# Two-layer graph attention on one core: four attention buffers turned in place through DRAM, four rotating PSUM banks, new order lists

### What is the reference?

```python
# layer 0, h = relu(layernorm(x)), 4 heads of 64
sim  = where(adj, (h @ Wq) (h @ Wk)^T * 64 ** -0.5, -max)
x    = x + softmax(sim) (h @ Wv) @ Wo + bo
# layer 1, g = relu(layernorm(x)), 8 heads of 64
m    = g @ map_w.T + map_b
cos  = unit(m) unit(m)^T * ~adj;  cos_adj = cos > 0.1
q, k = m @ q_w.T + q_b, m @ k_w.T + k_b
p    = softmax(where(adj, -1e10, q k^T / 8)) * keep
w    = cos_adj * p
Ax   = w (g @ gcn_map_w.T + gcn_map_b)
x    = x + relu(Ax @ gcn_W.T / (w.sum(-1) + 1))
```

### What does the change do?

Attention of layer 1 has four buffers, one a pair, in `att`; each is spilled to its own part of DRAM and read back turned into the same buffer, so `uT` is gone. The value product's result `oT1` and the step's output `rel` are placed in the same buffers too, one a pair. The value products and their transposes back take part in the rotation, which has four banks, 4 to 7. All order lists but SYNC are new; that of ScalarE is left out below.

```diff
     TENSOR = [
-        ("score", 0), "ht0a", "ht0b", ("k", 2), "qk0", "qk1", ("q", 2), ("cos", 0), "s0", "s1", ("score", 1), "qk2", "qk3",
-        ("vv", 0), "pt0", ("score", 2), ("cos", 1), "s2", "s3", "v0", "pt1", ("vv", 1), "pt2", "pt3", ("cos", 2), "av",
-        ("value", 0), ("cos", 3), "wo0", "wo1", ("k", 3), ("back", 0), ("q", 3), ("value", 1), "ht1a", "ht1b", ("back", 1),
-        ("score", 3), "m0", "m1", "m2", ("value", 2), "m3", "q0", ("back", 2), "ss", "q1", "k0", ("value", 3), "rt", "k1",
-        "bc0", "bc1", ("back", 3)
+        ("score", 0), "ht0a", "ht0b", ("q", 2), "qk0", "qk1", "qk2", ("score", 1), "s0", "s1", ("cos", 0), "qk3", ("k", 2),
+        ("k", 3), "pt0", "s2", "s3", ("score", 2), ("cos", 1), "v0", "pt1", ("q", 3), "pt2", "pt3", ("cos", 2), "av",
+        ("score", 3), ("cos", 3), "wo0", "wo1", ("vv", 0), ("vv", 1), "ht1a", "ht1b", ("value", 0), ("value", 1), "m0", "m1",
+        "m2", "m3", "q0", ("back", 0), ("back", 1), "ss", "q1", "k0", ("value", 2), ("value", 3), "rt", ("back", 2), "k1",
+        "bc1", "bc0", ("back", 3)
     ]
...
     VECTOR = [
-        "ht0a", "ht0b", ("score_a", 0), ("score_b", 0), ("k", 2), "qk0", "qk1", ("q", 2), "s0", "sum0", "s1", ("score_a", 1),
-        ("cos_a", 0), ("cos_b", 0), "qk2", ("score_b", 1), ("vv", 0), "qk3", ("flip_a", 0), ("flip_b", 0), "s2", "sum1", "s3",
-        "sum2", ("cos_a", 1), ("factor", 0), "v0", "sum3", ("cos_b", 1), ("flip_a", 1), ("flip_b", 1), ("score_a", 2),
-        ("vv", 1), ("score_b", 2), ("cos_a", 2), ("cos_b", 2), "av", ("flip_a", 2), "wo0", "wo1", ("flip_b", 2), ("back", 0),
-        ("factor", 1), "norm1", ("k", 3), ("q", 3), ("factor", 2), "ht1a", "ht1b", ("score_a", 3), ("score_b", 3), ("back", 1),
-        ("cos_a", 3), ("cos_b", 3), ("flip_a", 3), ("flip_b", 3), "stats0", "q0", "ss", ("factor", 3), ("back", 2), "q1",
-        "norm0", "k0", "rt", "bc0", "bc1", "k1", ("back", 3)
+        "ht0a", "ht0b", ("score_a", 0), ("q", 2), "qk0", ("score_b", 0), "qk1", "qk2", "s0", ("cos_a", 0), ("score_a", 1),
+        ("flip_a", 0), "sum0", "s1", ("score_b", 1), ("k", 2), "qk3", ("cos_b", 0), ("k", 3), "s2", ("cos_a", 1), "sum1", "s3",
+        ("flip_b", 0), ("factor", 0), "sum2", "sum3", ("cos_b", 1), "v0", ("score_a", 2), ("q", 3), ("score_b", 2),
+        ("flip_a", 1), ("cos_a", 2), ("cos_b", 2), "av", ("flip_b", 1), ("flip_a", 2), ("score_a", 3), "wo0", "wo1",
+        ("flip_b", 2), "norm1", ("vv", 0), ("score_b", 3), ("vv", 1), "ht1a", "ht1b", ("factor", 1), ("cos_a", 3),
+        ("cos_b", 3), ("flip_a", 3), ("flip_b", 3), "stats0", ("factor", 2), ("back", 0), "q0", "ss", ("factor", 3),
+        ("back", 1), "norm0", "q1", "k0", "rt", ("back", 2), "bc0", ("back", 3), "k1", "bc1"
     ]
     POOL = [
-        ("unit", 0), "mask0", ("unit", 1), "sum0", "mid", "sum1", "sum2", "sum3", "rstd1", ("back", 0), "m0", ("back", 1),
-        "m1", "m2", "m3", "rstd0", "pow", ("back", 2), "mask1", ("back", 3)
+        ("unit", 0), "mask0", "mid", "sum0", ("unit", 1), "sum1", "sum2", "sum3", "rstd1", "m0", "m1", "rstd0", "m2", "m3",
+        "pow", "mask1", ("back", 0), ("back", 1), ("back", 2), ("back", 3)
     ]
-    PBANKS = 3
+    PBANKS = 4
...
-    PRODUCTS = [s for s in TENSOR if isinstance(s, str) or s[0] in ("q", "k", "vv")]
+    PRODUCTS = [s for s in TENSOR if isinstance(s, str) or s[0] in ("q", "k", "vv", "value", "back")]
     OWN = [s for s in PRODUCTS if isinstance(s, str)]
-    LATER = [s for s in PRODUCTS if isinstance(s, tuple)]
+    LATER = [s for s in PRODUCTS if isinstance(s, tuple) and s[0] not in ("value", "back")]
     EARLY = [s for s in OWN if s[0] in "qk" and s[1].isdigit()]
-    bank_of = {s: 5 + k % PBANKS for k, s in enumerate(PRODUCTS)}
+    bank_of = {s: 4 + k % PBANKS for k, s in enumerate(PRODUCTS)}
...
-        att = sb("att", [128, 2, 4, 2, C, C, 32])
-        uT = sb("uT", [128, 2, C * N])
-        oT1 = sb("oT1", [128, N])
-
-        pick_f = uT[:, 0, :].rearrange("p (t m) -> p t m", m=128)
-        uT_blocks = uT[:, :, :].rearrange("p e n -> p (e n)").rearrange("p (r e c j f) -> p r e c j f", e=2, c=C, j=C, f=32)
-        gcn_rows = att[:, :, :, :, :, :, :].rearrange("p a b e c j f -> p (a b e c j f)").rearrange("p (h d) -> p h d", d=D)
-        map_raw = att[:, :, :, :, :, :, :].rearrange("p a b e c j f -> p (a b e c j f)").rearrange("p (h d) -> p h d", d=D)
-        rel = sb("rel", [128, C, 128])
+        att = sb("att", [128, PAIRS1, 4, 2, C, C, 32])
+        staged = att[:, 2, :, :, :, :, :].rearrange("p b e c j f -> p (b e c j f)").rearrange("p (e n) -> p e n", e=2)
+        oT1 = [att[:, p, 0, :, :, :, :].rearrange("p e c j f -> p (e c j f)") for p in range(PAIRS1)]
+        rel = [att[:, p, 1, :, :, :, :].rearrange("p e c j f -> p (e c j f)").rearrange("p (c d) -> p c d", c=C) for p in range(PAIRS1)]
...
-        v_bank = (bank[4], bank[4])
...
-                        sp.wait_ge(turned[(p + 2) % 4], BLOCK_MOVES * (a + (1 if p < 2 else 2)))
+                        sp.wait_ge(turned[p], BLOCK_MOVES * (a + 1))
                         sp.sem_inc(passed_sync, 1)
-                        sp.dma_start(scratch[p % 2, :, :, :, :], att[:, p % 2, :, :, :, :, :].rearrange("p b e c j f -> p b e (c j f)")).then_inc(spilled[p], 16)
+                        sp.dma_start(scratch[p, :, :, :, :], att[:, p, :, :, :, :, :].rearrange("p b e c j f -> p b e (c j f)")).then_inc(spilled[p], 16)
                     elif kind == "shift":
 
                         sp.wait_ge(spilled[p], 16 * (a + 2))
                         sp.sem_inc(passed_sync, 1)
-                        sp.wait_ge(uv_full, pairs(a, p))
-                        sp.sem_inc(passed_sync, 1)
                         for cols in range(4):
-                            sp.dma_start(uT_blocks[32 * cols:32 * cols + 32, :, :, :, :, :].rearrange("p r e c j f -> p r (e c j f)"),
-                                         scratch[p % 2, :, cols, :, :].rearrange("(r p) e x -> p r (e x)", p=32)).then_inc(turned[p], 16)
+                            sp.dma_start(att[32 * cols:32 * cols + 32, p, :, :, :, :, :].rearrange("p r e c j f -> p r (e c j f)"),
+                                         scratch[p, :, cols, :, :].rearrange("(r p) e x -> p r (e x)", p=32)).then_inc(turned[p], 16)
...
-                            dve.wait_ge(spilled[(p + 2) % 4], 16 * (a + (1 if p < 2 else 2)))
+                            dve.wait_ge(res_added, PAIRS1 * a + p + 1)
                             dve.sem_inc(passed_vector, 1)
                         for c in range(C):
-                            v_.tensor_tensor_reduce(out=att[:, p % 2, :, e, c, :, :].rearrange("p b j f -> p b (j f)"), in0=in_blocks(score_bank[e][:, c * N:c * N + N]), in1=in_blocks(mask1[:, c, :]),
+                            v_.tensor_tensor_reduce(out=att[:, p, :, e, c, :, :].rearrange("p b j f -> p b (j f)"), in0=in_blocks(score_bank[e][:, c * N:c * N + N]), in1=in_blocks(mask1[:, c, :]),
...
-                        dve.wait_ge(res_added, pairs(a, p))
-                        v_.scalar_tensor_tensor(rel[:, :, :].rearrange("p c (e d) -> p (c e) d", d=DH),
-                                                v_bank[1][:, 0:N].rearrange("p (x d) -> p x d", d=DH), 0.0,
+                        v_.scalar_tensor_tensor(rel[p].rearrange("p c (e d) -> p (c e) d", d=DH),
+                                                bank[bank_of[s]][:, 0:N].rearrange("p (x d) -> p x d", d=DH), 0.0,
...
-                    if a is not None:
+                    if a is not None and user[0] == "value":
+                        pe.wait_ge(oT1_ready, pairs(a - back, user[1]) + 1)
+                    elif a is not None and user[0] == "back":
+                        pe.wait_ge(rel_done, pairs(a - back, user[1]) + 1)
+                    elif a is not None:
                         pe.wait_ge(later_done, later_out_of_psum(a - back, user))
...
-                        pe.wait_ge(rel_done, pairs(a, p))
+                        empty(a, n, s)
                         if p == 0:
                             evicted(a, "vv", 1)
-                        values(v_bank[0][:, 0:N], v1, 2 * p, lambda e, jc: uT_blocks[:, :, e, :, jc, :].rearrange("p r c f -> p c r f")).then_inc(uv_full, 1)
+                        values(full[:, 0:N], v1, 2 * p, lambda e, jc: att[:, p, :, e, :, jc, :].rearrange("p r c f -> p c r f")).then_inc(uv_full, 1)
                     elif kind == "back":
                         pe.wait_ge(oT1_ready, pairs(a, p) + 1)
+                        empty(a, n, s)
                         for c in range(C):
-                            last = t_.transpose(v_bank[1][:, c * 128:c * 128 + 128], oT1[:, c * 128:c * 128 + 128], ident[:, :])
+                            last = t_.transpose(full[:, c * 128:c * 128 + 128], oT1[p][:, c * 128:c * 128 + 128], ident[:, :])
...
-    args.append(nc.dram_tensor("scratch", (2, 128, 4, 2, 128), F32, kind="Internal").ap())
```

(34 more changed lines are left out.)

### What does the profiler show before the change?

One profiled execution on the slowest core, in us unless ns is written; L12 is line 12 of the kernel. 1 busy time (PEld: TensorE's weight loads), 2 busy tenths in 40 slices (PEclk: granted clock), 3 DMA queues, 4 the chain that ended last, 5 costly groups with the idle time before them and its releaser, 6 DMA issues.

```text
span 3765.7 us, 101867 instructions
## 1 busy us (share of the span) xinstructions
PE 3665.0 (97%) x31020; PEld 3224.1 (86%) x31020; DVE 2723.6 (72%) x9432; ACT 1695.4 (45%) x5075; POOL 1357.2 (36%) x2069
## 2 busy tenths in 40 slices
PE   8999999999999999999999999999999999999997
PEld 5888888888888888888888888888888888888885
DVE  3777777777777777777777777777777777777765
ACT  2444444444444444444444444444444444444443
POOL 2333433433433333334334334334333333343331
PEclk9999999999999999999999999999999999999998
DMA  2223323233233233333232332322332333332323
GB/s 94 91 96 106 99 99 107 94 108 102 96 112 102 96 109 100 102 104 104 97 107 98 100 107 94 109 102 96 112 102 96 108 100 102 103 104 98 107 86 107
DMA packets 250601, 381.35 MB, mean 101 GB/s; under 512 B 41328, under 2 KB 173968, under 8 KB 250576
## 3 DMA queue, kind: packets, MB, share of 16 engines
q1 hardware_dynamic: 250304, 380.73, 30.4%
q0 software_dynamic: 272, 0.30, 0.0%
HBM read 179.61 MB, written 167.77 MB: 92 GB/s over the span
## 4 chain that ended last, share of the span: by engine, by line
PE 89%; DVE 5%; issue 4%; DMA 1%; DVEq 1%; POOL 0%; ACT 0%; SPq 0%; POOLq 0%; ACTq 0%
PE bank L949 35%; PE bank L957 19%; PE bank L973 14%; PE bank L981 8%; PE bank L942 7%; PE bank L1090 3%; DVE h L675 1%; DVE x_mid L824 1%; PE bank L1024 1%; PE bank L1102 1%; DVE rel L794 1%; PE bank L898 1%; PE bank L1096 1%; DVE mv L669 0%; DVE rec L785 0%
## 5 line engine op out<-in xcount | busy, mean ns | idle before, releaser
L605 ACT ACTIVATE att<-att,nmax 128x256 f32<-128x256 f32 x1024 | 508.1, 501 | 83.5 <-DVE nmax L760 83.5
L771 DVE SCALAR_TENSOR_TENSOR att<-bank,att 128x256 f32<-128x256 f32 x1024 | 404.9, 421 | 33.0 <-ACT att L605 18.3
L949 PE MATMUL bank<-gT,w_k 128*128 128x256 f32 x3072 | 417.2, 285 | 0.5 <-DVE k L841 0.5
L949 PE MATMUL bank<-gT,w_q 128*128 128x256 f32 x3072 | 414.6, 284 | 2.7 <-DVE w_k L698 1.4
L949 PEld LDWEIGHTS bank<-gT,w_map 128*128 128x128 f32 x3072 | 370.7, 188 | 34.3 <-issue 25.8
L949 PE MATMUL bank<-gT,w_map 128*128 128x256 f32 x3072 | 396.9, 285 | 1.1 <-DVE gT L801 1.1
L949 PE MATMUL bank<-hT,w_qkv 128*128 128x256 f32 x3072 | 392.6, 284 | 4.4 <-DVE hT L801 4.4
L949 PEld LDWEIGHTS bank<-gT,w_k 128*128 128x128 f32 x3072 | 386.7, 189 | 8.2 <-DVE k L841 0.7
L957 PE MATMUL bank<-w_v,gT 128*128 128x512 f32 x1536 | 385.2, 399 | 0.0
L949 PEld LDWEIGHTS bank<-hT,w_qkv 128*128 128x128 f32 x3072 | 373.2, 189 | 13.6 <-DVE w_o L689 4.8
L949 PEld LDWEIGHTS bank<-gT,w_q 128*128 128x128 f32 x3072 | 380.3, 189 | 3.7 <-DVE w_k L698 2.2
(11 more groups left out here) (136 smaller groups left out, 7042.9 us busy)
## 6 DMA issues: line engine op xcount, KB each, us to landing
scratch<-att SPq DMA_DIRECT2D x256, 512.0 KB, 2.6
uT<-scratch SPq DMA_DIRECT2D x1024, 128.0 KB, 3.0
x_in<-x SPq DMA_DIRECT2D x64, 512.0 KB, 3.7
x_res<-x_mid SPq DMA_DIRECT2D x64, 512.0 KB, 2.9
out<-x_res SPq DMA_DIRECT2D x64, 512.0 KB, 2.8
adj<-adj SPq DMA_DIRECT2D x64, 64.0 KB, 1.9
att<-gcn_map SPq DMA_DIRECT2D x1, 1024.0 KB, 10.9
att<-map_rows SPq DMA_DIRECT2D x1, 1024.0 KB, 6.4
```

Of the source, the lines that this page charges most:

```text
L605: s_.activation(e_sl, e_sl, ACT.Exp, bias=nmax1[:, p, c, e:e + 1], scale=-1.0, accum_out=esum1[:, p, c, e:e + 1]).then_inc(exp1_done, 1)
L771: v_.scalar_tensor_tensor(e_sl, in_blocks(gram_bank[e][:, c * N:c * N + N]), COS_THRESHOLD, e_sl, ALU.is_gt, ALU.mult, accum_out=usum1[:, ...
L949: last = t_.matmul(dst, w(ws, k)[:, t * 128:t * 128 + 128], rhs[:, rs, k, :], start=(k == 0 and i == 0), stop=(k == KT - 1 and i == 2))
```

### How fast was the old version?

| what | value |
|---|---|
| time, median of 3 | 3765.98 us |
| the profiled execution's own time | 3767.53 us |
| its span | 3765.7 us |
| TensorE (PE) matmuls busy | 3665.0 us, 97% |
| VectorE (DVE) busy | 2723.6 us, 72% |
| ScalarE (ACT) busy | 1695.4 us, 45% |
| GpSimd (POOL) busy | 1357.2 us, 36% |
| chain that ended last, by engine | PE 89%, DVE 5%, issue 4%, DMA 1% |
| granted TensorE clock, mean | 0.994 of full speed |

### Faster or slower?

The kernel now needs 2.7% less time.

After the change the kernel takes 3664.74 us (median of 4 runs, 3664.38 to 3665.34) against 3766.22 us before in the same comparison: a ratio of 0.9729, 95% interval 0.9718 to 0.9741.

The account below looks back on a forecast made before the run. The prediction took TensorE to bound the kernel. From 3766 us it took 53 us for the wait for h and 5 us in the tail, and added 6 us of new waits: 3714 us, range 3702 to 3755.

Parts of the forecast that it names:

- the ceiling: TensorE in the steady loop: busy 56.67 us a turn, so a new order can win at most 0.83 us a turn.
- 57.5 us as the length of a turn: Steady-state loop: one turn was taken as 57.5 us, with TensorE busy 56.67 us of it.
- The wait: Second layer's normalisation: transposes wait for VectorE's h, about 0.84 us a turn; two value projections fill it, saving 53 us.
- VectorE's shorter list: VectorE ahead of the second layer's normalisation: only one flip stays in front, back step and factors move behind; no separate size.
- The shared PSUM bank cost TensorE nothing visible: PSUM bank shared before the change: claimed to cost TensorE nothing visible, so no gain was set for it.
- 6 us of new waits: Small new TensorE waits, from VectorE's dense list in layer 0 and the first cosine product: 6 us added.
- 5 us in the tail: Attention's waits for the DRAM turn, 13.5 us in 3 waits: four buffers win back an estimated 5 us in the tail.

### Why was the prediction wrong?

The forecast was 3714 us, the measured time 3664.74 us against 3766.22 us before: right in direction, half in size. The main cause of the outcome is that one turn of the loop became 1.62 us shorter, 57.17 to 55.55 us, 63 times: about 0.91 us by TensorE's wait for the normalised rows h, which now has work to hide it, and 0.71 us by two trips fewer between TensorE's array shapes (128x128 for most products, 128x64 for the value products, 64x128 for the scores). One of these two trips is measured; the other is a remainder.

**The step that failed** is the ceiling: "0.83 us a turn is all that a new order can win there without fewer or shorter matmuls", with TensorE's 56.67 us of busy time a turn taken as fixed. Busy time contained what the order sets. It fell from 3665.0 to 3620.0 us with the same 31020 matmuls, as two groups of the trace before and two of the trace after show (matmuls by form: busy us, mean ns of one, idle before):

```profile
L981 PE MATMUL bank<-uT,v 128*64 128x256 f32 x2048 | 276.2, 390 | 13.5 <-DMA uT<-scratch 13.5
L949 PE MATMUL bank<-gT,w_map 128*128 128x256 f32 x3072 | 396.9, 285 | 1.1 <-DVE gT L801 1.1
```

```profile
L979 PE MATMUL bank<-att,v 128*64 128x256 f32 x2048 | 251.3, 387 | 7.4 <-DMA att<-scratch 3.5 <-DVE att L788 3.0 <-DVE v L725 0.9
L947 PE MATMUL bank<-gT,w_map 128*128 128x256 f32 x3072 | 380.3, 283 | 1.1 <-DVE gT L795 1.1
```

The mean time of one matmul hardly moves; the busy time of the group falls by 25 and 17 us, and the gaps where the shape of the product changes are counted in it. The new TensorE list puts the value products of pairs 0 and 1 and of pairs 2 and 3 side by side, and the scores of pair 3 beside its cosine product, which leaves six stretches of narrow products a turn instead of eight. In the kernel after, with only the adjacent value products taken apart again, two trips more, TensorE's busy time rose by 49.8 us and the kernel to 3716.74 us; the trips measured 0.35 and 0.36 us, and two short stalls make up most of the rest. The Trainium skill states in "TensorEngine Tiling (Array Packing)", section Tiling Modes, that a change of the tiling mode drains TensorE; the trace agrees, with 0.35 us a round trip. The trip saved at the scores was not tried by itself: 0.36 us is what remains of 1.62 after 0.91 and 0.35. A part of it stands at the products of 64x128, which by their starts took 8.35 us in one turn before and 8.10 us in one after. And the Trainium skill, "Trainium Kernel Development and Optimization", section Performance Expectations, calls matmul busy time a bad metric for how close a kernel is to its roofline because matmuls are pipelined; here 45 us of busy time went without one matmul less.

A smaller slip changed nothing in the sum: the prediction took 57.5 us as the length of a turn. That is the length of the stretch that was read, with 486 matmuls; a turn has 484 and took 57.17 us. The idle 0.83 us in it is right, as the stretch holds the wait once.

**The wait**, which was to go from every turn but the first because two value projections fill it, was named rightly and sized a little low. The two value projections, 5.60 us, now stand between the output projection and the transposes of the normalised rows, and the wait is gone from every turn but the first: 61.1 us in 64 waits before, 8.4 us in one after. The forecast gave 53 us. Before, 1.92 us passed from the last value product to those transposes, against 1.01 us after a value product with nothing to wait for: 0.91 us a turn, 57 us; 0.08 us a turn of it counted as busy. In the kernel after, with one of the two projections moved away again, the wait came back with 1.44 us a turn and the kernel took 3792.77 us. VectorE's shorter list helps as forecast, h is ready 4.36 us after the output projection (from the start of the next product) instead of 4.95, but with 5.60 us of work in between the kernel by these numbers does not need it.

**"The shared PSUM bank cost TensorE nothing visible"** was true of the rows and misleading. The value products and their transposes back had shared bank 4. In the kernel before, with nothing but the normalisation put ahead of the back step on VectorE, the wait for h vanished from all turns but the first and TensorE waited 1.62 us a turn for that bank instead: 3815.87 us. The bank did not cost time; it stood in the way of an order that has h sooner. It was not alone in that: with the four buffers and the rotation of four banks, the same swap in the old lists left 1.73 us a turn of waiting for another bank, and 3852.06 us. Nor did banks and buffers win anything alone: with the old lists they took 3804.45 us, and the new lists with the old banks 4121.11 us. Of these only both together are faster.

**The terms at the edges.** I set 6 us of new waits in the turn: there are none, the turn is busy from end to end. For the four buffers I set 5 us in the tail. The waits for the DRAM turn, all in the tail, fell from 13.5 to 3.5 us, other waits took part of that back, and the tail became 6.0 us shorter (56.2 to 50.2 us, from the last transposes of the inverse norms, which come once a turn, to the end). But 4.6 us were lost at the start (those transposes first start at 106.4 instead of 101.8 us). Most of that goes with the clock: from 30 to 52 us of the span the granted clock was 0.71, against 0.84 before, and the kernel after with the adjacent value products taken apart, which has the same steps up to there and 0.84, reached them at 103.3 us. That the 6 us set for waits are close to these 4.6 is chance. The terms add up to the span: 63 x 1.61 + 6.0 - 4.6 = 102.8 us against 102.7 us.

### What carries over to other kernels?

Where TensorE is busy nearly all the time, count how often a turn changes the shape of its products before calling busy time a floor: read start to start across each change, and put narrow products side by side. Judge a resource such as a shared PSUM bank not by the waits that it shows but by the orders that it rules out. And change order and banks together: a rotation of N banks looks back N products, however small these are, so a two-transpose step in it can turn a free bank into a wait.

### What did the runs show of the hardware?

- A trip of TensorE from 128x128 products to a stretch of 128x64 products and back cost 0.35 to 0.36 us, read in three places (the kernel before against the kernel after, and twice with the adjacent value products taken apart again), and is shown as busy time, not as a wait.
- A change of the data type alone, without a change of shape, cost nothing that the starts show. In the kernel after, two f32 transposes stand between products that the kernel declares as float32r (the rows print both as f32), all in the full array:

```profile
1550.62 0.38 PE L1023 MATMUL bank<-ident,att 128*128 128x128 f32 x2
1550.76 1.66 PE L947 MATMUL bank<-gT,w_k 128*128 128x256 f32 x12
1552.26 0.64 PE L1101 MATMUL bank<-rnT,pick 128*128 128x256 f32 x4
```

  The two start 0.14 us ahead of the next product, and the 12 products then take 1.50 us instead of the 1.42 us of a run after its like (1523.45 to 1524.87 us in the kernel before): 0.22 us for two transposes, 0.11 us each, which is their own spacing (8 of them ahead of a product with `w_q` took 0.85 us, 1553.97 to 1554.82).
- Waits of 0.1 us or so before a product appear in no list of waits: when one value projection was moved away from the wait that it fills, TensorE's busy time grew by 21.8 us, 0.35 us a turn, and 0.30 us of that are 0.17 and 0.13 us ahead of two products, beyond the waits named there.
- TensorE's busy time also grows with a lower clock. With the old banks under the new lists, where a turn holds about 5 us of named waits, 25 turns took 63.7 us instead of 62.2. In the one read closely, TensorE had just waited 0.68 us; then the granted clock was 0.55 from 1606.5 to 1610.0 us, near the lower of its two levels (1.2 of 2.4 GHz), and two groups of 12 products took 2.13 and 2.40 us, start to start, instead of 1.51 and 1.50 a turn earlier. In 55.55 us of the kernel after, without a wait, it stayed at 1.00.
